# A recommendation tower on one core: an order of its own for the last macro tile, joins in halves, and the store moved in SyncE's queue

**Profiler page.** One profiled execution on the slowest core, in us unless ns is written; L12 is line 12 of the kernel. 1 busy time (PEld: TensorE's weight loads), 2 busy tenths in 40 slices (PEclk: granted clock), 3 DMA queues, 4 the chain that ended last, 5 costly groups with the idle time before them and its releaser, 6 DMA issues.

```text
span 466.2 us, 8681 instructions
## 1 busy us (share of the span) xinstructions
PE 406.2 (87%) x3384; PEld 384.0 (82%) x3384; DVE 292.0 (63%) x445; ACT 244.2 (52%) x542; POOL 278.3 (60%) x263
## 2 busy tenths in 40 slices
PE   1766796899997999889998999889997999859977
PEld 1755795889997899779997899779996899759866
DVE  4998658775756767394756767395756766323241
ACT  2443564484439534674438434674439444664442
POOL 0888777877674576647674576647575576617000
PEclk9999999999999999999999999999999999969979
DMA  7996152314216141335213261224117231102000
GB/s 195 257 260 168 46 124 63 76 39 100 60 46 97 50 100 41 67 60 102 57 47 98 50 98 45 71 56 114 41 45 99 56 92 46 46 7 58 1 1 0
DMA packets 24609, 35.92 MB, mean 77 GB/s; under 512 B 6297, under 2 KB 18721, under 8 KB 24569
## 3 DMA queue, kind: packets, MB, share of 16 engines
q1 hardware_dynamic: 16376, 18.57, 19.6%
q0 software_dynamic: 8192, 16.79, 13.8%
HBM read 35.33 MB, written 0.01 MB: 76 GB/s over the span
## 4 chain that ended last, share of the span: by engine, by line
PE 65%; DVE 15%; ACT 7%; DMA 7%; issue 5%; SPq 1%; ACTq 0%
PE gram_ps L407 19%; PE x_ps L388 12%; PE x_ps L389 11%; DVE hot L814 11%; PE tail_ps L448 5%; PE tail_ps L449 5%; PE tail_ps L450 5%; DMA ids_all<-in_selected_ids_dram 4%; PE x_ps L371 4%; ACT x L603 3%; PE tail_ps L440 3%; ACT pairs L603 2%; DVE pairs L793 2%; DVE gram L793 1%; ACT gram L603 1%
## 5 line engine op out<-in xcount | busy, mean ns | idle before, releaser
L337 POOL DMA_INDIRECT rows<-in_tbl_dram,ids_sb x256 | 277.6, 1084 | 151.1 <-PE x_ps L388 65.8
L814 DVE TENSOR_TENSOR hot<-ids_all,row_f 125x1024 fp32r<-125x1024 int32 x160 | 188.9, 1220 | 70.4 <-DMA ids_all<-in_selected_ids_dram 36.0
L388 PE MATMUL x_ps<-hot,table_hi 125*128 125x256 f32 x640 | 164.6, 294 | 29.8 <-DVE hot L814 17.5
L389 PE MATMUL x_ps<-hot,table_lo 125*128 125x256 f32 x640 | 157.8, 283 | 0.0
L388 PEld LDWEIGHTS x_ps<-hot,table_hi 125*128 125x128 f32 x640 | 122.3, 191 | 38.9 <-issue 30.8
L389 PEld LDWEIGHTS x_ps<-hot,table_lo 125*128 125x128 f32 x640 | 122.6, 192 | 0.0
L407 PE MATMUL gram_ps<-x 128*108 128x108 f32 x1024 | 111.1, 262 | 1.3 <-issue 1.3
L407 PEld LDWEIGHTS gram_ps<-x 128*108 128x108 f32 x1024 | 105.2, 178 | 3.2 <-issue 2.1
L603 ACT ACTIVATE picked<-x_ps 128x256 f32<-128x256 f32 x80 | 30.7, 384 | 93.4 <-PE x_ps L389 92.8
L603 ACT ACTIVATE gram<-gram_ps 44x208 f32<-44x208 f32 (+3 forms) x136 | 46.0, 338 | 40.3 <-PE gram_ps L407 37.1
L793 DVE COPY gram<-gram_ps 44x208 f32<-44x208 f32 (+1 forms) x120 | 44.3, 369 | 22.2 <-PE gram_ps L407 18.6
(11 more groups left out here) (79 smaller groups left out, 348.5 us busy)
## 6 DMA issues: line engine op xcount, KB each, us to landing
ids_all<-in_selected_ids_dram SPq DMA_DIRECT2D x80, 128.0 KB, 6.0
rows<-in_tbl_dram,ids_sb POOLq DMA_INDIRECT x256, 2.6
x<-in_tbl_dram SPq DMA_DIRECT2D x6, 448.0 KB
stage<-in_tbl_dram SPq DMA_DIRECT2D x3, 448.0 KB
rows<-in_r_dense_features_dram SPq DMA_DIRECT2D x16, 64.0 KB, 1.9
stage<-in_W_pairs_dram SPq DMA_DIRECT2D x1, 702.0 KB
stage<-in_W_dense_dram SPq DMA_DIRECT2D x2, 256.0 KB
stage<-in_W_dram SPq DMA_DIRECT2D x1, 512.0 KB
```

Of the source, the lines that this page charges most:

```text
L337: pool.indirect_dma_start(out=rows[t][:, slot, :], out_offset=None, in_=tables[GATHERED[slot - 1]], in_offset=bass.IndirectOffsetOnAxis(ap ...
L388: first = pe.matmul(bank, table_hi[j][:, c, :], v, start=(c == 0), stop=False)
L389: last = pe.matmul(bank, table_lo[j][:, c, :], v, start=False, stop=(c == VC - 1))
L814: dve.tensor_tensor(hot[h][:], ids_all[0:VK, j % IDS, :].unsqueeze(1).broadcast_to([VK, HALF, MACRO]), row_f[0:VK, these].unsqueeze(2).bro ...
```

**Old kernel.**

| what | value |
|---|---|
| median of three runs | 470.6 us (466.63 to 472.57) |
| profiled execution | 468.04 us, its span 466.2 us, granted clock 0.977 |
| PE (products) busy | 406.2 us, 87% |
| DVE busy | 292.0 us, 63% |
| ACT busy | 244.2 us, 52% |
| POOL busy | 278.3 us, 60% |
| chain that ended last | PE 65%, DVE 15%, ACT 7%, DMA 7%, issue 5% |

**Task.**

```python
# 2048 samples, 26 tables of 128-wide rows, F = 27 features
e = stack([tbl_f[ids[:, f]] for f in range(26)], axis=1)         # (2048, 26, 128)
combined = concatenate([dense[:, None, :], e], axis=1)           # (2048, 27, 128)
inter = einsum('bfd,bgd->bfg', combined, combined)
iu, ju = triu_indices(27, k=1)                                   # 351 pairs
z = concatenate([dense, inter[:, iu, ju]], axis=1)
h = concatenate([z, dense], axis=1)                              # (2048, 607)
h = maximum(h @ W_top1 + b_top1, 0)                              # (2048, 512)
h = maximum(h @ W_top2 + b_top2, 0)                              # (2048, 256)
y = h @ W_top3                                                   # (2048, 1)
```

**Patch.** The last macro tile gets functions of its own on TensorE, ScalarE and VectorE. In them the pairs, chunks and layers of the tile ahead stand further back, its second and third layer behind the last product of x. The last tile's uses of PSUM are dealt to four banks by a list. `join` copies five tables at a time: the first half for a macro tile's first tile stands behind `pick(m, 6)` of the tile ahead, the second behind the first transposes; in the second tile they stand ahead of `pick(m, 0)` and behind `pick(m, 4)`. SyncE's store of y stands one macro tile later in its queue, behind the loads of dense rows. The third layer moves behind the transposes at the end of the ordinary macro tile.

```diff
+    LAST_BANKS = [2, 3, 2, 3, 0, 2, 3, 1, 0, 2, 3, 1, 0, 2]
     def tail_at(m, q):
         if is_last(m):
-            return q % 4, m * (T_USES // 2) + (q // 4 + 1) if q % 4 < 2 else q // 4
+            i = LAST_BANKS[q]
+            return i, LAST_BANKS[:q].count(i) + (m * (T_USES // 2) + 1 if i < 2 else 0)
...
         # SyncE, next_inputs(m)
                     load_dense(m, t)
+                if m >= 3:
+                    store(m - 3)
                 for j in range(IDS, NS):
                     sp.wait_ge(hot_ready, m * (2 * NS) + 2 * (j - IDS + 1))
                     load_ids_all(m, j)
...
-            next_inputs(1)
-            for m in range(2, NM):
+            for m in range(1, NM):
                 next_inputs(m)
-                store(m - 2)
-            store(NM - 2)
-            store(NM - 1)
+            for m in range(NM - 3, NM):
+                store(m)
...
         # TensorE, end of the ordinary macro tile
                 gram_products(m, 1, 2)
-                if before:
-                    layer3(m - 1)
-                if ahead:
-                    select(m, 9)
-                    transposes(m + 1, 0, 0)
+                select(m, 9)
+                transposes(m + 1, 0, 0)
                 gram_products(m, 1, 3)
-                if ahead:
-                    transposes(m + 1, 0, 1)
+                transposes(m + 1, 0, 1)
+                if before:
+                    layer3(m - 1)
+
+            def last_tile(m):                      # TensorE
+                transposes(m, 0, 2)
+                transposes(m, 0, 3)
+                pair_transposes(m - 1, 0)
+                pair_transposes(m - 1, 1)
+                transposes(m, 0, 4)
+                gram_products(m, 0, 0)
+                gram_products(m, 0, 1)
+                pair_transposes(m - 1, 2)
+                pair_transposes(m - 1, 3)
+                transposes(m, 1, 0)
+                transposes(m, 1, 1)
+                chunk_transposes(m - 1, 0)
+                chunk_transposes(m - 1, 1)
+                gram_products(m, 0, 2)
+                gram_products(m, 0, 3)
+                chunk_transposes(m - 1, 2)
+                transposes(m, 1, 2)
+                transposes(m, 1, 3)
+                layer1(m - 1, 0)
+                transposes(m, 1, 4)
+                layer1(m - 1, 1)
+                gram_products(m, 1, 0)
+                gram_products(m, 1, 1)
+                layer1(m - 1, 2)
+                gram_products(m, 1, 2)
+                layer1(m - 1, 3)
                 gram_products(m, 1, 3)
+                layer2(m - 1, 0)
+                pair_transposes(m, 0)
+                pair_transposes(m, 1)
+                layer2(m - 1, 1)
+                pair_transposes(m, 2)
+                pair_transposes(m, 3)
+                layer3(m - 1)
...
-            def join(m, t):
+            def join(m, t, part):                  # ScalarE
+                j0, j1 = part * IDS, (part + 1) * IDS
                 wait(act, gram_filled, (m - 1) * (TILES * UNITS) + (t + 1) * UNITS)
...
-                copy(x_slots(t, 1 + NG, F).rearrange("d b f -> d f b"),
-                     picked[:, :, t * P:(t + 1) * P]).then_inc(joined[t], 1)
+                copy(x_slots(t, 1 + NG + j0, 1 + NG + j1).rearrange("d b f -> d f b"),
+                     picked[:, j0:j1, t * P:(t + 1) * P]).then_inc(joined[t], 1)
...
-                join(m, 1)
-                if ahead:
-                    pick(m, 0)
+                join(m, 1, 0)
+                pick(m, 0)
...
+                pick(m, 4)
+                join(m, 1, 1)
...
+                pick(m, 6)
+                join(m + 1, 0, 0)
...
+                pick(m, 9)
+                transposes(m + 1, 0, 0)
+                join(m + 1, 0, 1)
+                gram_products(m, 1, 3)
+                transposes(m + 1, 0, 1)
                 if before:
                     layer3(m - 1)
-                if ahead:
-                    pick(m, 9)
-                    join(m + 1, 0)
-                    transposes(m + 1, 0, 0)
-                gram_products(m, 1, 3)
-                if ahead:
-                    transposes(m + 1, 0, 1)
```

More of the change, by code:

```diff
@@ L105, in dlrm_kernel @@
     T_USES = Q_Y + 1
-    assert T_USES % 2 == 0
+    LAST_BANKS = [2, 3, 2, 3, 0, 2, 3, 1, 0, 2, 3, 1, 0, 2]
+    assert T_USES % 2 == 0 and T_USES == len(LAST_BANKS)
     def tail_at(m, q):
         if is_last(m):
-            return q % 4, m * (T_USES // 2) + (q // 4 + 1) if q % 4 < 2 else q // 4
+            i = LAST_BANKS[q]
+            return i, LAST_BANKS[:q].count(i) + (m * (T_USES // 2) + 1 if i < 2 else 0)
         return q % 2, m * (T_USES // 2) + (q // 2 + 1)
@@ L228, in dlrm_kernel @@
         tail_filled = sem("tail_filled")
+        last_tail_filled = sem("last_tail_filled")
         paced = sem("paced")
@@ L234, in x_slots, with tail_done @@
             return x[:, t * P:(t + 1) * P, s0:s1]
+        def tail_done(m, q):
+            return (last_tail_filled, q + 1) if is_last(m) else (tail_filled, m * T_USES + (q + 1))
         def wait_tail_moved(eng, m, q):
@@ L400, in gram_products @@
                         pe.wait_ge(x_moved[i], x_before(m, x_end(m, t), i))
-                    pe.wait_ge(joined[t], m + 1)
+                    pe.wait_ge(joined[t], 2 * (m + 1))
                 k = t * UNITS + u
@@ L432, in pair_transposes @@
                                         gram[:, f:f + 2, :].rearrange("p f g -> p (f g)"), ident[0:SW, 0:SW])
-                last.then_inc(tail_filled, 1)
+                last.then_inc(tail_done(m, 0)[0], 1)
             def chunk_transposes(m, c):
@@ L484, in layer3, with macro_tile @@
                                      start=(c == 0), stop=(c == N2 - 1))
-                last.then_inc(tail_filled, 1)
-            def macro_tile(m, before, ahead):
+                last.then_inc(tail_done(m, 0)[0], 1)
+            def macro_tile(m, before):
                 transposes(m, 0, 2)
-                if ahead:
-                    select(m, 0)
+                select(m, 0)
                 if before:
@@ L495, in macro_tile @@
                 transposes(m, 0, 3)
-                if ahead:
-                    select(m, 1)
+                select(m, 1)
                 if before:
@@ L501, in macro_tile @@
                 transposes(m, 0, 4)
-                if ahead:
-                    select(m, 2)
+                select(m, 2)
                 if before:
@@ L513, in macro_tile @@
                     layer1(m - 1, 0)
-                if ahead:
-                    select(m, 3)
+                select(m, 3)
                 transposes(m, 1, 1)
@@ L519, in macro_tile @@
                     layer1(m - 1, 1)
-                if ahead:
-                    select(m, 4)
+                select(m, 4)
                 transposes(m, 1, 2)
@@ L525, in macro_tile @@
                     layer1(m - 1, 2)
-                if ahead:
-                    select(m, 5)
+                select(m, 5)
                 transposes(m, 1, 3)
@@ L531, in macro_tile @@
                 transposes(m, 1, 4)
-                if ahead:
-                    select(m, 6)
+                select(m, 6)
                 gram_products(m, 1, 0)
@@ L536, in macro_tile @@
                     layer2(m - 1, 0)
-                if ahead:
-                    select(m, 7)
+                select(m, 7)
                 gram_products(m, 1, 1)
@@ L541, in macro_tile @@
                     layer2(m - 1, 1)
-                if ahead:
-                    select(m, 8)
+                select(m, 8)
                 gram_products(m, 1, 2)
+                select(m, 9)
+                transposes(m + 1, 0, 0)
+                gram_products(m, 1, 3)
+                transposes(m + 1, 0, 1)
                 if before:
                     layer3(m - 1)
-                if ahead:
-                    select(m, 9)
-                    transposes(m + 1, 0, 0)
-                gram_products(m, 1, 3)
-                if ahead:
-                    transposes(m + 1, 0, 1)
+            def last_tile(m):
[25 more added lines that the diff above has]
+                layer1(m - 1, 3)
+                gram_products(m, 1, 3)
+                layer2(m - 1, 0)
[5 more added lines that the diff above has]
+                layer3(m - 1)
+                for c in range(KC):
+                    chunk_transposes(m, c)
+                for n in range(N1):
+                    layer1(m, n)
+                for n in range(N2):
+                    layer2(m, n)
+                layer3(m)
             for j in range(NS):
@@ L558, in _ @@
             transposes(0, 0, 1)
-            macro_tile(0, False, True)
+            macro_tile(0, False)
             pe.wait_ge(w_lo_ready, 4)
@@ L562, in _ @@
             for m in range(1, NM - 1):
[L563 to L573, removed]
+                macro_tile(m, True)
+            last_tile(NM - 1)
         def gram_diagonal(eng, copy, e, m, k, unit):
@@ L622, in pick @@
                 else:
```

(153 more changed lines are left out.)

**Outcome.** The edit saved 5.8% of the run time.

The changed kernel takes 440.64 us (median of ten runs, 437.6 to 443.32); the kernel before took 467.15 us, median of ten runs too. The ratio is 0.9419, with a 95% interval from 0.9384 to 0.9454. The profiled execution took 443.52 us with a span of 441.7 us, against 466.2 before: 24.5 us less.

The account below looks back on a forecast made before the run. TensorE was taken to bound the kernel, waiting for the others around every macro tile change. The terms 12 + 9 = 21 us, of which 19 kept, gave 470.6 - 19 = 452 us, with a range of 445 to 461.

Parts of the forecast that it names:

- The two waits at the tile change: Around every macro tile change, TensorE waits 5.4 us for one-hot blocks and 9.2 us for copies out of the transposes.
- the 12 us: Ordinary tile changes: 12 of 14.6 us of TensorE's waits taken as removed by the later store and joins cut in two.
- The last tile: Last macro tile: products, gathers and second half start sooner, 7.6 us, and layers fill a wait, 1.5 us; 9 us forecast.
- layers that fill the wait for the last copies: Last macro tile: second and third layer of the tile ahead fill the wait for the last copies, some 1.5 us.
- The fear that pairs on two banks: Slower case: last-tile pairs on two banks and half joins stop TensorE 4.02 us three more times, nothing gained: 483 us.
- The deduction: Whole kernel: of the 21 us sum only 19 kept, allowing for waits that reappear.
- the base: Time of the kernel before, 470.6 us, from which the forecast subtracted 19 us.

**Why the forecast of 452 us was too high.**

**The outcome and its main cause.** The kernel went from 467.15 to 440.64 us, ratio 0.9419; faster was forecast, but the range ended at 445. Most of the gain is time that TensorE lost around the change from one ordinary macro tile to the next: a tile fell from 52.4 to 48.8 us, 17.8 of the 24.5 us between the two profiled spans. Three edits make it together. Moving the store of y alone in the kernel before took a tile to 50.8 us. With the third layer moved as well, joins still whole, it took 49.6; with the joins halved instead, 49.5; with both, 48.8. (The last tile's own order, also in these last three, left the ordinary tiles at 52.2 us when it was tried alone.) The third layer's move alone made a tile 56.9 us and the kernel 490.05, because the store waits for it and the next tile's row numbers stood behind the store; putting the store back in the changed kernel gave 56.2 us a tile and 480.03. So the third layer's move pays only with the store's; the half joins alone were not tried in the kernel before.

**The two waits at the tile change: real and removed, but the 12 us came out right partly by luck.** The forecast named late row numbers behind the store, which TensorE feels as a wait for one-hot blocks, and copies held up by the whole join, and took 12 of 14.6 us as removed. In five ordinary tiles these two waits were 13.0 us and fell by 9.1: the copies' 7.6 us went whole, the one-hot blocks' fell from 5.4 only to 3.9. That the idle time of TensorE still fell by 12.3 us, from 16.2 to 3.9, comes from waits of up to 0.5 us in front of the pair transposes, 2.8 us in all, which the forecast had not named. With the store moved alone the wait behind the join stayed at 7.6 us, so the two were separate, as assumed. But late row numbers are not all that makes TensorE wait for one-hot blocks. With the store moved alone that wait was gone, yet the 0.8 us a tile in the changed kernel stands at the same place as one of 0.80 us in the kernel before (at 310.14 us, in the lines further down), behind five pair transposes and a transpose of rows. VectorE, which no longer waits for row numbers, copies `pairs` there first and builds the block after it:

```profile
298.06 0.36 PE L396 MATMUL x_ps<-hot,table_hi 125*128 125x256 f32 x1 [0.80 <-DVE hot L872]
```

```profile
294.97 1.81 DVE L851 COPY pairs<-tail_ps 64x72 f32<-64x72 f32 x8
296.70 2.34 DVE L872 TENSOR_TENSOR hot<-ids_all,row_f 125x1024 fp32r<-125x1024 int32 x2
```

**The step that failed: the term of 12 us for the ordinary tiles, which priced a wait by the idle time that its row shows.** The ordinary tiles gave 17.8 us: 12.3 of idle time and 5.6 of busy time that the sum did not have. The busy time that the page of the profile gives TensorE in these tiles fell from 245.65 to 240.08 us, with 2,118 and 2,117 products recorded and a granted clock of 1.00 in both. Part of every stop is counted as busy. In the timeline of the kernel before, products follow one another after 0.12 us but each is shown for 0.28:

```profile
309.07 0.27 PE L371 MATMUL x_ps<-ident,rows 128*128 128x128 f32 x1
310.14 0.35 PE L388 MATMUL x_ps<-hot,table_hi 125*128 125x256 f32 x1 [0.80 <-DVE hot L814]
310.33 0.28 PE L389 MATMUL x_ps<-hot,table_lo 125*128 125x256 f32 x1
310.45 0.28 PE L388 MATMUL x_ps<-hot,table_hi 125*128 125x256 f32 x1
```

The stop at 310.14 is shown as 0.80 us, though the next start is 310.14 - 309.07 = 1.07 us after the last one, where about 0.12 would do; and the first product after it holds the next one for 0.19 us instead of 0.12. By these rows a stop costs an estimated 0.2 us more than it shows. The trace as a whole agrees. Taken from start to start, against the usual distance of the same two kinds of product, the 25 stops of the kernel before in these tiles cost about 21 us, shown as 16.2; the five of the kernel after cost about 5, shown as 3.9. That is some 3.5 of the 5.6 us; the rest is spread over single distances that are a little longer, and was not traced further. The Trainium skill says in its page "Perfetto Trace Analysis", section "Identifying the Most-Contended Engine", that the busy share of products is not a good measure of how close a kernel is to the roofline, because pipelined instructions look smaller in the trace. This trace agrees that the measure misleads: busy time fell by 5.6 us for the same products, while the time of weight loads changed by 1.2 (233.28 to 232.08). But here each product looks longer than its distance to the next, 0.28 against 0.12 us.

**The third layer: not priced in the ordinary tile.** The forecast spoke of it only at the end of the last tile. Its 0.95 us now stand where TensorE waited for ScalarE's copies. Put back in its old place, with all else changed, a tile took 49.5 us instead of 48.8, and the kernel 445.29.

**The last tile: right in kind, a little too high.** 9 us were forecast: 7.6 from products and gathers that start sooner and 1.5 from layers that fill the wait for the last copies. From the last products of the tile ahead to the end it is 7.6 us less. The first products come 8.4 us sooner, as forecast, the gathers that wait for ticks 7.1; these gathers still hold the tile's second half, with a stop of 3.66 us. The pair transposes begin 6.6 us sooner, and from there to the end it takes about 1.0 us less. How much of that the layers give is not shown, since the granted clock of this end is 1.00 instead of 0.83. Nor did the forecast price the clock: from the last join on, 3.6 us of the saving is busy time, for as many products at a mean clock of 0.94 instead of 0.86. With the last tile's order alone the kernel took 458.93 us, and the stretch from the last join on 55.6 instead of 63.4 us. The fear that pairs on two banks would stop TensorE three more times for 4.02 us did not come true: the two waits in front of these pair transposes are 0.43 and 0.30 us.

**The deduction and the base.** Two microseconds were kept back for waits that reappear, though in taking 12 of 14.6 the forecast had already left 2.6 us standing; 3.9 were left. And the forecast counted from 470.6 us, the median of three runs, where ten runs gave 467.15. Together, the busy time (5.6), the base (3.5) and the deduction (2) make 11.1 of the 11.4 us by which the forecast missed. Smaller errors of both signs about cancel: the last tile gave 1.4 us less than forecast and the first two tiles took 0.9 us more, while the medians fell by 2.0 us more (26.5) than the two profiled spans (24.5).

**What to carry to other kernels.**

The loads in SyncE's queue stood behind a store that waited up to 25.9 us for its data: look at what each store waits for, and put it behind the loads that are due earlier, before moving the work that releases it. Price a repeated stall by the time from one tile to the next, against a tile without stops, and not by the idle times alone: the record of TensorE's products showed 16.2 us of stops that cost about 21. Look also at what else the late engine has to do: 0.8 us a tile of the wait for one-hot blocks came back without late row numbers. Moves of this kind are not additive: the third layer's, which cost 4.5 us a tile alone, saved 0.7 to 1.2 us a tile once the store was out of the way.

**What the runs showed that was not expected.**

With the store put back in the changed kernel, stops of about 5 us once per tile took the mean granted clock of the ordinary tiles from 1.00, its full 2.4 GHz, to 0.94, with a part of the time at the lower level of 1.2 GHz, and TensorE's busy time for the same products from 240.08 to 250.88 us. There, 10.8 us more busy time came with 26.1 us more idle time, about 0.4 us for each. Stops of at most 1.5 us, in the kernel before, left the clock of these tiles at 1.00.
